# The last three samples of a token-routed chain: their tail written out in one order on three engines, and the residual moved behind the norm on GpSimd

**Profiler page.** One profiled execution on the slowest core, in us unless ns is written; L12 is line 12 of the kernel. 1 busy time (PEld: TensorE's weight loads), 2 busy tenths in 40 slices (PEclk: granted clock), 3 DMA queues, 4 the chain that ended last, 5 costly groups with the idle time before them and its releaser, 6 DMA issues.

```text
span 443.2 us, 8314 instructions
## 1 busy us (share of the span) xinstructions
PE 401.6 (91%) x2544; PEld 347.6 (78%) x2544; DVE 216.5 (49%) x775; ACT 178.6 (40%) x498; POOL 151.5 (34%) x211
## 2 busy tenths in 40 slices
PE   2559849999999999998998999999999999997896
PEld 2533449999999999998896998998989989884553
DVE  4798812456621111112173482863836729356673
ACT  2652424543333242424426365444553553532501
POOL 3769321432323132323133252341532414222020
PEclk9988959999999999999999999999999999998999
DMA  7899555567454646465354344373443653202000
GB/s 260 327 420 376 163 208 186 214 253 245 144 195 161 209 155 219 146 214 190 126 206 168 120 178 155 123 275 127 176 145 121 223 176 133 87 20 67 22 25 24
DMA packets 18616, 77.39 MB, mean 175 GB/s; under 512 B 3597, under 2 KB 5838, under 8 KB 12046
## 3 DMA queue, kind: packets, MB, share of 16 engines
q1 hardware_dynamic: 13966, 63.85, 39.7%
q0 software_dynamic: 4320, 12.33, 8.3%
q10 hardware_dynamic: 288, 0.69, 0.5%
HBM read 66.50 MB, written 10.35 MB: 173 GB/s over the span
## 4 chain that ended last, share of the span: by engine, by line
PE 78%; DVE 10%; DMA 6%; ACT 3%; issue 2%; SPq 1%; POOLq 0%; POOL 0%; ACTq 0%; DVEq 0%
PE ps L921 31%; PE ps L944 28%; PE ps L760 4%; PE ps L970 3%; PE ps L961 3%; DMA late<-returned 3%; PE ps L985 2%; DMA xt<-tokens_early,row_of 2%; PE ps L992 2%; PE ps L825 1%; DMA b_bc<-in_style 1%; PE ps L905 1%; PE ps L808 1%; DVE st L1049 1%; DVE late L1493 1%
## 5 line engine op out<-in xcount | busy, mean ns | idle before, releaser
L921 PE MATMUL ps<-xt_t,w_e 128*128 128x128 f32 x1248 | 149.5, 279 | 0.5 <-DVE xt_t L1380 0.5
L921 PEld LDWEIGHTS ps<-xt_t,w_e 128*128 128x128 f32 x1248 | 145.9, 195 | 4.4 <-issue 2.7
L706 ACT ACTIVATE hid_t<-ps,b_col 128x128 f32<-128x128 f32 x312 | 89.2, 369 | 135.0 <-PE ps L921 134.7
L944 PE MATMUL ps<-w_sb,hid_t 128*128 x624 | 141.7, 380 | 1.4 <-issue 0.7
L944 PEld LDWEIGHTS ps<-w_sb,hid_t 128*128 128x128 f32 x624 | 115.5, 190 | 16.6 <-issue 2.2
L547 POOL DMA_INDIRECT returned<-y_sb,row_of x39 | 39.9, 1024 | 146.4 <-DVE y_sb L1393 146.4
L1380 DVE COPY xt_t<-ps 128x256 f32<-128x256 f32 x39 | 16.5, 424 | 108.6 <-PE ps L760 108.6
L1393 DVE TENSOR_TENSOR y_sb<-ps,b_bc 128x256 f32<-128x256 f32 x39 | 16.5, 423 | 63.9 <-PE ps L944 63.9
L542 POOL DMA_INDIRECT xt<-tokens,row_of x30 | 31.5, 1051 | 23.1 <-POOL row_of L537 18.4
L553 POOL TENSOR_TENSOR frs<-fve,half 128x2 f32<-128x2 f32 x8 | 6.7, 839 | 54.3 <-DVE fve L1424 54.3
L760 PE MATMUL ps<-head,xt 128*128 128x128 f32 (+1 forms) x86 | 16.1, 271 | 6.9 <-DMA xt<-tokens_early,row_of 6.3
(11 more groups left out here) (229 smaller groups left out, 441.1 us busy)
## 6 DMA issues: line engine op xcount, KB each, us to landing
w_e<-in_w SPq DMA_DIRECT2D x39, 1024.0 KB, 5.0
w_sb<-in_w SPq DMA_DIRECT2D x8, 1024.0 KB, 11.0
late<-returned SPq DMA_DIRECT2D x16, 256.0 KB, 5.8
x_sb<-in_x SPq DMA_DIRECT2D x4, 512.0 KB, 5.4
out_y<-late SPq DMA_DIRECT2D x16, 128.0 KB, 2.4
lay<-in_lay SPq DMA_DIRECT2D x1, 1088.0 KB, 9.6
late<-in_tw SPq DMA_DIRECT2D x1, 1024.0 KB, 7.2
late<-in_tss SPq DMA_DIRECT2D x1, 1024.0 KB, 7.2
```

Of the source, the lines that this page charges most:

```text
L706: act.activation(hid_t[:, j % 2, c], ps[(HB * j + f) % 2][:, n * P:(n + 1) * P], ACT.Relu, bias=b1_col[:, j % 2, c:c + 1]).then_inc(sm["re ...
L921: ins = pe.matmul(ps[part_no % 2][:, c * P:(c + 1) * P], w1_e[:, j % 2, k, n * P:(n + 1) * P], xt_t[:, j % 2, k], start=k == 0, stop=k == ...
L944: ins = pe.matmul(ps[4][:, 0:D], hid_t[:, j % 2, c], w2_sb[:, ds(e, 1), c, :], start=c == 0, stop=c == FC - 1)
```

**Old kernel.**

- time, median of 3: 449.25 us (449.09 to 449.35)
- the profiled execution: 445.0 us, its span 443.2 us
- busy share of the span: PE 91%, PEld 78%, DVE 49%, ACT 40%, POOL 34%
- matmuls of experts (L921, L944): 291.2 us of PE's 401.6 us
- mean granted TensorE clock: 0.976
- from the last expert matmul (400.7 us) to the end: about 42.5 us

**Task.**

```python
# x: (8, 256, 256) float32
# layer 0: layernorm, style, router, two of 8 experts (256 -> 1024 -> 256), residual
x = x + sum_k gate_k * (relu(h @ exp_w1[e_k] + exp_b1[e_k]) @ exp_w2[e_k] + exp_b2[e_k])
# layer 1: adapter with a domain's matrix, then a layernorm over features
h = gelu(x @ down_W.T + down_b) @ expert_W[dom].T + expert_b[dom] + domain_emb[dom]
x = layernorm(h @ up_W.T + up_b + x, axis=-1) * ln_gamma + ln_beta
# layer 2: rotate each group of four features by theta and phi
x = rotate(x, theta, phi)
# layer 3: norms over (tokens, features) of a whole sample, twice
def norm(v): return (v - v.mean((-2, -1))) * rsqrt(v.var((-2, -1)) + 1e-5) * gamma + beta
o = silu(scale * norm(x) + shift) @ W_in + b_in
o = silu(scale * norm(o) + shift) @ W_out + b_out
out = o + x
```

**Patch.**

`TAIL` is 80. Up to it the loops are as before; from it on VectorE, ScalarE and TensorE no longer take their work from the offsets but from a list written out. On VectorE sample 6's `spread_first` now stands ahead of sample 5's `finish`; the rest keeps its order. On ScalarE `evacuate_in(6)` stands ahead of `evacuate_x1(7)` and of the dummy Gelu, which stands right behind it, and `silu_second`, `silu_first` and `gelu` keep their order. On TensorE the number and place of the `idle` matmuls change, and `sample_mean` of the second norm of sample 6 stands ahead of `down(7)`. On GpSimd `residual` waits for `spread_first` of the same sample, and is issued one half step later, for all eight samples. SyncE's program is the same.

```diff
--- before.py
+++ after.py
@@ -75,6 +75,8 @@
 
 OPENS = (35, 41, 47, 53, 59, 65, 71, 79)
 HALVES = OPENS[B - 1] + 18
+
+TAIL = OPENS[B - 2] + 9
 
 
 def tiles_for(b):
@@ -564,6 +566,8 @@
                 if b == 0:
                     pool.wait_ge(sm["bc_loaded"], 16)
                 pool.wait_ge(sm["x3_done"], b + 1)
+
+                pool.wait_ge(sm["s1_done"], KC * (b + 1))
                 pool.tensor_tensor(x_sb[:, HT * b:HT * (b + 1), :], x3[:, b % 2],
                                    bc3[:, 2].unsqueeze(1).to_broadcast([P, HT, D]), ALU.add
                                    ).then_inc(sm["x3b_done"], 1)
@@ -581,8 +585,8 @@
                     scatter_rows(tile - 2)
                 on(s, s3=[lambda: root_time(4)], s5=[lambda: keep_tokens(2)], s4=[lambda: root_time(5)],
                    s9=[lambda: keep_tokens(3)])
-                at(s, (root_sample(1, "ve2_done", "grs2_done"), 13), (root_sample(0, "ve_done", "grs_done"), 9),
-                   (residual, 9), (root_tokens, 6))
+                at(s, (root_sample(1, "ve2_done", "grs2_done"), 13), (residual, 10),
+                   (root_sample(0, "ve_done", "grs_done"), 9), (root_tokens, 6))
 
         @block.scalar
         def _(act):
@@ -732,11 +736,6 @@
                 act.wait_ge(sm["x1t_done"], b + 1)
                 act.copy(x1_t[:, b % 2].rearrange("p k s -> p (k s)"), ps[5][:]).then_inc(sm["x1t_ready"], 1)
 
-            def prime_gelu(b):
-
-                if b == B - 1:
-                    act.activation(primed[:], half[:, 0:1], ACT.Gelu)
-
             def gelu(b):
                 after(act, sm["up_done"], b, 2)
                 act.wait_ge(sm["down_done"], b + 1)
@@ -752,7 +751,19 @@
                    s4=[lambda: take_logits(3), lambda: take_rows(3), lambda: apply_style(4)],
                    s6=[lambda: take_logits(4), lambda: take_rows(4), lambda: apply_style(5)],
                    s8=[lambda: take_logits(5), lambda: take_rows(5)], s12=[gate])
-                at(s, (silu_second, 15), (evacuate_in, 12), (silu_first, 11), (gelu, 5), (prime_gelu, 4), (evacuate_x1, 4))
+                if s < TAIL:
+                    at(s, (silu_second, 15), (evacuate_in, 12), (silu_first, 11), (gelu, 5), (evacuate_x1, 4))
+            silu_second(B - 3)
+            silu_first(B - 2)
+            evacuate_in(B - 2)
+
+            act.activation(primed[:], half[:, 0:1], ACT.Gelu)
+            evacuate_x1(B - 1)
+            gelu(B - 1)
+            silu_second(B - 2)
+            silu_first(B - 1)
+            evacuate_in(B - 1)
+            silu_second(B - 1)
 
         @block.tensor
         def _(pe):
@@ -1006,10 +1017,6 @@
                 pe.wait_ge(sm["xnt_ready"], 4)
                 pe.wait_ge(sm["slots_ready"], 2)
 
-            def fill(n):
-
-                return lambda b: idle(n, 0) if b == B - 1 else None
-
             turn_rows(0)
             for s in range(HALVES):
                 tile, odd = divmod(s, 2)
@@ -1023,9 +1030,31 @@
                    s2=[lambda: turn_tokens(5)], s3=[lambda: route_tokens(3)], s5=[lambda: route_tokens(4)],
                    s6=[lambda: rank_tokens(2)], s7=[lambda: route_tokens(5)], s9=[lambda: index_tokens(2), lambda: rank_tokens(3)],
                    s12=[lambda: index_tokens(3)], s13=[lambda: plan_tiles(PLAN_B, TILES - EARLY)])
-                at(s, (out_of, 15), (fill(11), 14), (sample_mean(1, "m2_done", "mm2_done"), 12), (into, 11),
-                   (fill(8), 11), (fill(11), 10), (fill(20), 7), (sample_mean(0, "x3_done", "m_done"), 8), (turn_x3, 8),
-                   (up, 5), (fill(5), 5), (down, 4), (fill(3), 4), (turn_x1, 3), (fill(14), 2))
+                if s < TAIL:
+                    at(s, (out_of, 15), (sample_mean(1, "m2_done", "mm2_done"), 12), (into, 11),
+                       (sample_mean(0, "x3_done", "m_done"), 8), (turn_x3, 8), (up, 5), (down, 4), (turn_x1, 3))
+
+            one, two = B - 2, B - 1
+            idle(6, 0)
+            out_of(B - 3)
+            into(one)
+            idle(10, 0)
+            turn_x1(two)
+            sample_mean(1, "m2_done", "mm2_done")(one)
+            down(two)
+            idle(2, 0)
+            up(two)
+            idle(5, 0)
+            out_of(one)
+            idle(18, 0)
+            sample_mean(0, "x3_done", "m_done")(two)
+            turn_x3(two)
+            idle(11, 0)
+            into(two)
+            idle(8, 0)
+            sample_mean(1, "m2_done", "mm2_done")(two)
+            idle(11, 0)
+            out_of(two)
 
         @block.vector
         def _(dve):
@@ -1544,10 +1573,33 @@
                    s9=[lambda: pick(3), lambda: dve.sem_inc(sm["gate_exp"], 1)], s10=[lambda: queue(3)],
                    s11=[lambda: mark(3)], s12=[plan_rest], s14=[lambda: take_plan(EARLY, TILES, 2), lambda: table(1, NG)],
                    s16=[gate], s33=[lambda: dve.memset(ad[A:A + 1], 1.0).then_inc(sm["ad_ready"], 1)])
-                at(s, (finish, 16), (spread_second, 14), (variance(1, "mm2_done", "q2_step", "ve2_done"), 13),
-                   (centre_second, 13), (second_stats, 12), (spread_first, 10),
-                   (variance(0, "m_done", "q_step", "ve_done"), 9), (centre_first, 9), (norm_tokens, 7), (rotate, 7),
-                   (add_adapter, 6), (combine, 3))
+                if s < TAIL:
+                    at(s, (finish, 16), (spread_second, 14), (variance(1, "mm2_done", "q2_step", "ve2_done"), 13),
+                       (centre_second, 13), (second_stats, 12), (spread_first, 10),
+                       (variance(0, "m_done", "q_step", "ve_done"), 9), (centre_first, 9), (norm_tokens, 7), (rotate, 7),
+                       (add_adapter, 6), (combine, 3))
+            one, two = B - 2, B - 1
+            variance(0, "m_done", "q_step", "ve_done")(one)
+            centre_first(one)
+            spread_first(one)
+            finish(B - 3)
+            combine(two)
+            second_stats(one)
+            variance(1, "mm2_done", "q2_step", "ve2_done")(one)
+            centre_second(one)
+            spread_second(one)
+            add_adapter(two)
+            norm_tokens(two)
+            rotate(two)
+            finish(one)
+            variance(0, "m_done", "q_step", "ve_done")(two)
+            centre_first(two)
+            spread_first(two)
+            second_stats(two)
+            variance(1, "mm2_done", "q2_step", "ve2_done")(two)
+            centre_second(two)
+            spread_second(two)
+            finish(two)
 
 
 def layouts(inputs):
```

**Outcome.** The edit saved 1.5% of the run time.

The kernel after takes 442.33 us (442.01 to 442.59, 4 executions), the kernel before 449.17 us beside it (448.39 to 449.35, 4 executions). The ratio is 0.9851, with a 95% interval of 0.9834 to 0.9868: 6.8 us faster, outside of the range that was given.

What follows compares the result with a forecast made beforehand. Behind half step 80 the prediction took the kernel to be bound by sample 7's chain, whose parts take turns on the engines. An earlier down product (2.8 us) plus the residual (0.8 us) gave 3.6 us: 445.6 us, range 444.4 to 447.2 us.

Steps and rivals of the forecast that it cites:

- 0.8 for the residual: Sample 7's first norm: without GpSimd's residual beside it 1.0 us less, some 0.2 lost to filling matmuls, 0.8 us net.
- the prediction's floor: Sample 7's combine: begins at 410.08 us, hard behind the landing of its fetch, which the change does not touch.
- the filling matmuls ahead of sample 7's input product: TensorE, late in sample 7's chain: eleven filling matmuls were to cost some 0.2 us of the residual's 1.0 us.
- the first term: Sample 7's down product: starts near 413.4 us instead of 416.21, which saves 2.8 us.
- the six fills: TensorE before sample 5's output product: six filling matmuls keep it at full clock, 2 us instead of 3.61 us.
- VectorE's norm: VectorE: sample 6's first norm no longer waits for sample 5's output product, helping sample 6's input product start earlier.
- 4 us for an earlier input product: Sample 6's input product: starts some 4 us earlier, so nothing of sample 6 stands in sample 7's way.
- The forecast of faster: Whole kernel: faster by over 0.2%, with a chance of 0.93.
- The forecast way to a slower kernel: Ahead of sample 7's transpose: clock falls despite six matmuls, transpose near 418 us, kernel about 451.4 us; slower had chance 0.04.

**Why the prediction was wrong.**

It said faster, by 3.6 us, to 445.6 us with a range down to 444.4 us; the kernel takes 442.3 us where before takes 449.2.

**The main cause of the 6.8 us** is the place of the filling matmuls (on ones, their result read by nobody) on TensorE. Before, fourteen of them stood between sample 5's output product and sample 6's input product, on the path; the change puts ten behind the input product, where TensorE would wait for sample 7's fetched rows. With the change as it is, but the fourteen put back between the two products, and the six and the ten gone, the kernel took 446.39 us, against 442.46 us on the same chip: 3.9 of the 5.3 us that the change gives there (3.5 of 5.1 us without the slowest execution of each). With the six kept and only the others moved back it took 445.07 us; with only the six taken away 442.84 us. So the place alone is worth 2.2 us between these two on one chip, and 3.6 us where neither kernel has the six (446.39 and 442.84 us, on two chips). The place needs VectorE's part of the change: with the fourteen taken out of the kernel before, and sample 6's norm still behind sample 5's finish, the kernel took 448.39 us, no less than before's 447.73 us.

The place acts in two ways. First, the fills made the input product 3.5 us late (14.3 against 10.8 us behind the start of the last expert product), and ScalarE, which evacuates it and loads a table before it turns to sample 7, with it: in the profile with the fills back the down product of sample 7 comes 19.2 us behind the same point, with the change 16.1 us. The whole tail shows it, with the clock at 1.00 from 411 us on in each of these profiles: from the last expert product to the end of the span the profile with the fills back needs 45.3 us and those of the kernel after 42.1 us, all with the residual moved.

Second, the clock: in some executions with fills between the two products it is low a second time, while only sample 7 is under way. The profile of the kernel before with the residual alone moved (450.25 us) lost 2.8 us of path at a mean clock of 0.60 in the fills and of 0.57 between the down product and the adapter sum; the one with the six and fourteen between (442.71 us) had 0.67 from 412 to 416 us. Three other profiles with fills between (before, before with VectorE's order, and the one with the fills back, at 445.0 to 445.9 us) had 1.00 there, and so had all four with the ten behind the input product. How often it happens in executions that were not profiled is not shown; what they do show is the scatter, 441.1 to 443.4 us in twelve executions with the ten behind (the kernel after twice, and the one without the six), 444.3 to 450.6 us in the kernel before.

**The size of the saving in the traces was nearly right.** The prediction took 2.8 us for the earlier down product and 0.8 for the residual. The profiles, laid over each other at the last expert product, show 3.1 and 1.0 us. At the first, sample 7's combine (VectorE's sum of the fetched rows) began 0.7 us earlier than the prediction's floor. Some 0.5 us of that is a transfer that happened to be quicker, 3.0 us from issue to landing where before's took 3.5 us; the other 0.2 us is VectorE, which before was busy for that long behind the landing. So the floor was read rightly to 0.2 us, and with before's transfer the first term would have been near 2.7 us. At the second, the filling matmuls ahead of sample 7's input product were expected to eat 0.2 us, and did not.

**The step that failed** is the first term of the sum, 2.8 us for an earlier down product of sample 7: its size, and one of its two reasons. It was read off one execution, and then subtracted, with the 0.8 us of the residual, from the median of others, as if the profile showed one of them. It did not: the profiled execution took 445.0 us, 4.2 us less than the median, and that figure stood in the table. Timed, the written-out order alone, with the residual in its old place, gave 4.6 us between the medians (443.66 us against 448.25 us), where its profile shows 2.7 us in the tail. So the term was some 1.8 us too small: what the order takes away from executions slower than the profiled one was put at nothing. The size of the miss is not sharp (the interval of the ratio, 0.9889 to 0.9954, is 2.1 to 5.0 us), but the eight executions of the kernel after say the same: their median, 442.45 us, lies 5.6 us under that of all later executions of before (448.1 us), and less 1.0 us for the residual that is 4.6 us.

In 52 later executions of before, on two chips, those with a mean granted clock of 0.972 or less (17) took 448.7 to 450.6 us, and those of 0.982 or more (11) 444.3 to 447.4 us, so the clock has a part in it; that the saving lies where the clock is low in the last 40 us is an inference, from the two profiles named above and from the smaller scatter, as none of before's longer executions was profiled. Besides, the same profile of a slower kernel (450.25 us) lost 3.2 us ahead of the last expert product, where the written-out order has not begun. The 1.2 us that are left between 5.6 us (4.6 and 1.0 for the residual) and 6.8 us are mostly luck: the four executions of before beside the result lay 0.3 to 1.3 us above the 448.1 us that is the median of all later ones.

**The reasons given for this term** were the six fills and VectorE's norm. That fourteen fills leave the path between the two products, worth 2.2 to 3.9 us by the runs above, is named nowhere in the prediction, though its 4 us for an earlier input product need it: the six were to give 1.6 us of them (2 us for 3.61 us), and VectorE's norm gave nothing with the fourteen in place. The forecast of faster came true mainly by a part of the change that it did not name.

**The six fills would keep the clock up: wrong for the kernel after.** In both of its profiles the clock fell in spite of them (0.58 from 404 to 408 us in the first; the six took 2.77 us, where six of them at full clock took 1.46 us), and without them the kernel takes 442.84 us against 442.33 and 442.46 us. In two other profiles with the six, of the written-out order alone and of fourteen fills between, it stayed at 1.00 there and sample 5's output product took the forecast 2 us (1.97 us). With the ten behind the input product this makes no difference that the times show, as sample 7 waits for its rows until then; with fourteen between, the kernel took 445.07 us with the six and 446.39 us without, on two chips and within the scatter. The forecast way to a slower kernel (451.4 us; its terms add up to 451.6 us) began as in the kernel after; but the stretch was over before sample 7's chain began, and the wait for its rows absorbed nearly all of it.

**VectorE's norm ahead of the finish gives nothing alone**: 448.17 us against 448.25, ratio 1.0018 (0.9988 to 1.0049). TensorE is in the fourteen fills at that time. The fills taken out alone gave nothing either, as the input product then waited 2.03 us for ScalarE's silu, behind that norm, and ran at half clock. Each of the two is worth something only with the other.

**The residual** moved alone gave 1.0 us between medians, with an interval (ratio 0.9952 to 1.0013) that also holds none. The written-out order without it took 443.66 us, 1.2 us more than the kernel after on another chip (442.46 us). The profile shows the mechanism: VectorE's two operations of the norm took 1.87 us while GpSimd's sum of 1.26 us ran, and 0.88 us without it. The Trainium skill, GPSIMD Engine Reference, Key points, has VectorE and GpSimd share their SBUF interfaces, with contention for VectorE's operations that read two inputs in SBUF. The norm's operations read two, and the trace agrees.

Left open: why the clock falls in one execution of the same kernel and not in the next. The Trainium skill, TensorE: Matmul & The Clock Gate, Part 1, says that the stretches over which the gate looks at activity run free of the kernel's start, so that the point where it switches varies between executions. No run here shows that for one kernel: only the kernel after was profiled twice, and the clock fell behind 404 us both times. Between kernels the place varied: half clock began between 404 and 408 us in most, behind 412 us in the one with fourteen fills between, and not at all in the last 40 us in the one of the written-out order alone, with the last expert product starting between 396 and 400 us. Open too is how the 1.3 to 3.4 us that are left of the gain with the fourteen fills back divide. One part is the residual, 1.0 us in the profiles. The rest can only be VectorE's order, the six, and the three fills fewer further on, as the orders of ScalarE and of TensorE's other work are the same in both kernels.

**What to carry to other kernels.**

In this kernel filling matmuls belonged behind the last product that others wait for and ahead of a wait that was sure to come, for fetched rows; ahead of a product that could run, fourteen of them lengthened the path by 3.19 us, and by 4.46 us where the clock was low for a part of them. Before one counts on a new place for work, it is worth writing out what each engine does in which order, before and after: here it shows that of the order that is written out only VectorE's pair and the fills are new. Before subtracting from a measured median, hold the profiled execution's own time against it: 445.0 beside 449.2 us says that the profile lacks something that most executions have, and that a change may gain or lose that as well.

**What had not been expected.**

- Fourteen matmuls that nobody reads, taken out of the path, made nothing faster (448.39 against 447.73 us before); in that profile the clock stood at 0.50 from 405 to 422 us.
- The same kernel before scattered over about 6 us on a single core (52 later executions), and with the ten fills behind the input product over 2.3 us (12 executions of the kernel after and the one without the six). Four executions do not show this: the four of before beside the result lay within 1.0 us.
- The fetch of sample 6's rows moved all that follows by some 1.6 us from one profiled execution to another: its second half was there at 379.4 us before and at 380.9 us after, though no edit acts on it; in ten profiles its wait was either 0.15 to 0.19 us or 1.5 to 1.8 us.
